# A second DMA issuer for the diagonal blocks of the key products, and three buffers instead of two

## The diff under test

The stores of the diagonal blocks for the second value head move from SyncE's queue to GpSimd's, four for each slot, with semaphores of their own. The buffer of copied products gets a third copy, and ScalarE and the loads of lanes wait for both sets of stores. The scratch `step` of the solve is laid over `decay`, so the scan that writes `decay` waits for the solve of the group before; both are VectorE's.

```diff
-    STORES = 1 + QUADS * GROUPS
+    STORES = 1 + QUADS
+    RINGK = 3
...
-        kkS = sb("key_kkS", [P, 2, WIDE])
+        kkS = sb("key_kkS", [P, RINGK, WIDE])
...
-        step = sb("lane_step", [P, MOST, (QUAD // 2) * (QUAD // 2 - 1)])
+        step = decay[:, :, :, :].rearrange("p h i j -> p h (i j)")
...
                 def store_products(q):
                     h, c = divmod(q, CHUNKS)
                     sp.wait_ge(kk_cp, q + 1)
-                    sp.dma_start(m.kk_dram[L][h, c], kkS[:, q % 2, :]).then_inc(kk_out[q % 2], 16)
+                    sp.dma_start(m.kk_dram[L][h, c], kkS[:, q % RINGK, :]).then_inc(kk_out[q % RINGK], 16)
                     for r in range(QUADS):
                         rows = slice(r * QUAD, (r + 1) * QUAD)
-                        own = by4(kkS[rows, q % 2, :])[:, :, rows]
-                        for g in range(GROUPS):
-                            lane = r * QUAD + (c * GROUPS + g) * BATCH
-                            sp.dma_start(m.own_dram[L][h, lane:lane + BATCH].rearrange("b i j -> i b j"),
-                                         own).then_inc(kk_out[q % 2], 16)
+                        own = by4(kkS[rows, q % RINGK, :])[:, :, rows]
+                        lane = r * QUAD + c * GROUPS * BATCH
+                        sp.dma_start(m.own_dram[L][h, lane:lane + BATCH].rearrange("b i j -> i b j"),
+                                     own).then_inc(kk_out[q % RINGK], 16)

                 def load_lanes(h):
-                    for par in range(2):
-                        sp.wait_ge(kk_out[par], 16 * STORES * (h + 1) * CHUNKS // 2)
+                    for i in range(RINGK):
+                        sp.wait_ge(kk_out[i], 16 * STORES * len(range(i, (h + 1) * CHUNKS, RINGK)))
+                        sp.wait_ge(own_out[i], 16 * QUADS * len(range(i, (h + 1) * CHUNKS, RINGK)))
...
                 def copy_products(q):
                     act.wait_ge(kk_mm, q + 1)
-                    if q >= 2:
-                        act.wait_ge(kk_out[q % 2], 16 * STORES * (q // 2))
-                    nc.scalar.activation(kkS[:, q % 2, :], kk[:, q % 2, :], ACT.Copy).then_inc(kk_cp, 1)
+                    if q >= RINGK:
+                        act.wait_ge(kk_out[q % RINGK], 16 * STORES * (q // RINGK))
+                        act.wait_ge(own_out[q % RINGK], 16 * QUADS * (q // RINGK))
+                    nc.scalar.activation(kkS[:, q % RINGK, :], kk[:, q % 2, :], ACT.Copy).then_inc(kk_cp, 1)
...
                     dve.wait_ge(gains_ok, last_of[k] + 1)
+                    if k >= 1:
+                        dve.wait_ge(solve, STEPS * k)
...
+            @block.gpsimd
+            def _(pool):
+                for q in range(SLOTS):
+                    h, c = divmod(q, CHUNKS)
+                    pool.wait_ge(kk_cp, q + 1)
+                    for r in range(QUADS):
+                        rows = slice(r * QUAD, (r + 1) * QUAD)
+                        lane = r * QUAD + (c * GROUPS + 1) * BATCH
+                        pool.dma_start(m.own_dram[L][h, lane:lane + BATCH].rearrange("b i j -> i b j"),
+                                       by4(kkS[rows, q % RINGK, :])[:, :, rows]).then_inc(own_out[q % RINGK], 16)
```

More of the change, by code:

```diff
@@ L328, in key_blocks @@
             "gains_ok", "lane_cleared", "prep", "solve", "tt_ok", "minus_ok"))
-        k_out, kk_out, t_out, tt_out = by_parity("k_out"), by_parity("kk_out"), by_parity("t_out"), sem("tt_out")
+        k_out, t_out, tt_out = by_parity("k_out"), by_parity("t_out"), sem("tt_out")
+        kk_out = [sem(f"kk_out_{i}") for i in range(RINGK)]
+        own_out = [sem(f"own_out_{i}") for i in range(RINGK)]
         bank = lambda b: slice(b * P, (b + 1) * P)
```

## The program it belongs to

```python
mixed = silu(causal_conv(x @ W_qkv, conv_w))      # 4 taps, per channel
q, k, v = split(mixed)                            # 16 key heads, 32 value heads, 128 wide
k = l2norm(k); q = l2norm(q) * DK ** -0.5         # each key head serves two value heads
def step(S, inp):
    qt, kt, vt, gt, bt = inp
    S = S * exp(gt)
    u = (vt - kt @ S) * bt
    S = S + outer(kt, u)
    return S, qt @ S
```

## Baseline

| what | value |
|---|---|
| time, median of 3 runs | 4951.69 us (4949.87 to 4952.98) |
| profiled execution's own time | 4951.72 us |
| its span | 4949.9 us |
| TensorE matmuls, weight loads | 90%, 74% of the span |
| VectorE, ScalarE, GpSimd | 78%, 61%, 14% of the span |
| keys' stage, first to last copy of products | 298.2 to 683 us in layer 0, and again up to 3102.2 us in layer 1 |

### Profiler output for the unedited kernel

How to read it: one execution, slowest core, us unless ns; L and a number is a source line. 1 busy time by engine, 2 the same in 40 slices (tenths; PEclk the granted TensorE clock), 3 DMA queues, 4 the chain that set the end, 5 groups by cost and what they waited for, 6 DMA issues and landing times. The chain is left out here.

```text
span 4949.9 us, 93402 instructions
## 1 busy us (share of the span) xinstructions
PE 4443.0 (90%) x32596; PEld 3643.5 (74%) x32596; DVE 3852.1 (78%) x8126; ACT 2999.4 (61%) x9834; POOL 692.1 (14%) x740
## 2 busy tenths in 40 slices
PE   5899937999999999999969988299999999999998
PEld 3577736888888888888845877188888888887887
DVE  6838887888888888888841587788888888888886
ACT  1145526777777777777611555366666676767665
POOL 0000001122121221212200000021212122221211
PEclk8999968999999999999969999599999999999999
DMA  1035543222232222222200555322222222222222
GB/s 56 28 96 158 166 123 92 77 82 75 79 87 72 80 71 85 80 77 80 61 30 15 144 165 166 100 77 77 83 73 79 72 81 74 80 76 80 71 80 63
DMA packets 637757, 422.56 MB, mean 85 GB/s; under 512 B 458344, under 2 KB 533656, under 8 KB 636846
## 3 DMA queue, kind: packets, MB, share of 16 engines
q1 hardware_dynamic: 637294, 416.62, 29.2%
HBM read 296.24 MB, written 120.16 MB: 84 GB/s over the span
## 5 line engine op out<-in xcount | busy, mean ns | idle before, releaser
L1204 DVE SCALAR_TENSOR_TENSOR conv_l<-mix_l,taps_l,conv_l 128x512 f32<-128x512 f32 x1152 | 865.0, 751 | 270.3 <-ACT conv_l L1031 243.0
L837 PE MATMUL pj_l<-x_high,w_high_l 128*128 128x512 f32 x1280 | 588.2, 460 | 160.3 <-ACT w_high_l L1040 160.3
L837 PE MATMUL pj_l<-x_high,w_low_l 128*128 128x512 f32 x1280 | 521.1, 407 | 41.8 <-DVE W_l L1292 41.8
L837 PE MATMUL pj_l<-x_low,w_high_l 128*128 128x512 f32 x1280 | 512.5, 400 | 0.0
L1406 POOL TENSOR_TENSOR fac_l<-den_l,powers 128x4 f32<-128x4 f32 x256 | 258.0, 1008 | 1783.7 <-DVE den_l L1327 1779.8
L1005 PE MATMUL gb_l<-wo_l,gT_l 128*128 128x256 f32 x2048 | 478.7, 384 | 0.0
L1172 ACT ACTIVATE Z_l<-gb_l 128x128 f32<-128x128 f32 x1024 | 267.9, 289 | 307.1 <-PE gb_l L996 307.1
L1005 PEld LDWEIGHTS gb_l<-wo_l,gT_l 128*128 128x128 f32 x2048 | 372.6, 190 | 67.8 <-ACT Z_l L1172 24.4
L1337 DVE SCALAR_TENSOR_TENSOR x<-gb_l,fac_l,x 128x256 f32<-128x256 f32 x1024 | 413.0, 477 | 9.0
L837 PEld LDWEIGHTS pj_l<-x_high,w_high_l 128*128 128x128 f32 x1280 | 241.6, 189 | 231.3 <-ACT w_high_l L1040 160.9
L1163 ACT ACTIVATE y_l<-gb_l 128x512 f32<-128x512 f32 x256 | 153.2, 598 | 397.8 <-PE gb_l L969 393.1
(11 more groups left out here) (203 smaller groups left out, 10449.0 us busy)
## 6 DMA issues: line engine op xcount, KB each, us to landing
rows_l<-rows_dram SPq DMA_DIRECT2D x128, 1024.0 KB, 5.5
k_dram<-kT_l SPq DMA_DIRECT2D x128, 256.0 KB, 2.3
kk_dram<-key_kkS_l SPq DMA_DIRECT2D x128, 256.0 KB, 2.4
kq_l<-k_dram SPq DMA_DIRECT2D x128, 256.0 KB, 3.2
kkS_l<-kk_dram SPq DMA_DIRECT2D x128, 256.0 KB, 5.7
w_raw_l<-in_wx SPq DMA_DIRECT2D x32, 640.0 KB
own_dram<-key_kkS_l SPq DMA_DIRECT2D x1024, 16.0 KB, 1.7
lane_k_l<-own_dram SPq DMA_DIRECT2D x32, 512.0 KB, 4.4
```

The costliest lines, as they stand in the source:

```text
L837: ins = nc.tensor.matmul(pj_bank(c, t), wt[:, k, t, :], xt[:, k, :, at], start=(k == 0 and n == 0), stop=(k == KD - 1 and n == 2))
L1204: ins = nc.vector.scalar_tensor_tensor(out, mix[:, t, :, i:i + P], wt(i), out, ALU.mult, ALU.add)
```

## Measured

Run time went down by 1.5%.

The changed kernel took 4878.19 us (median, 4877.72 to 4881.88) against 4951.65 us before: a ratio of 0.9852, 95% interval 0.9837 to 0.9867, or 73.5 us less. The profiled execution's span fell from 4949.9 to 4875.9 us.

What follows compares the result with a forecast made beforehand. SyncE's queue was taken to bound the keys' stage once solved blocks are stored. A gain of 79 us in both layers, less some 12 us, from 4951.65 us gave 4885 us, range 4865 to 5000.

Steps and rivals of the forecast that it cites:

- SyncE's queue binds the stage once solved blocks are stored: Keys' stage: eight block issues take SyncE 3.81 us, 6.42 behind solved blocks' stores, making slots 6.28 us instead of 5.44.
- the third buffer lets ScalarE run ahead: Keys' stage, copies of products: the change lets ScalarE run one slot further ahead; no separate gain given.
- a slot falls to TensorE's 5.44 us: Keys' stage: with about 1.9 us a slot off SyncE, TensorE's 5.44 us should bind, down from 6.28 us.
- 79 us could be gained: Keys' stages: about 47 slots of each layer gain 0.84 us, 39 us a layer, 79 us in both.
- some 12 us stay behind: Taken off the gain: bursts still hold up the keys' two-buffer stores, and SyncE waits for GpSimd's stores before loading lanes.
- 41 us of VectorE for two heads: Keys' stage: VectorE follows TensorE, its busy time about 41 us for two heads against TensorE's 8 x 5.44 = 43.5 us.
- GpSimd might need about 2 us for a store: Keys' stage: by itself or held up by VectorE, 8 us slots, about 5155 us; chance of any slower result 0.31.

## Looking back

### Why the prediction was right

The main cause: in the keys' stage SyncE's queue was full. It spent 3.81 us of a slot (one key head and one chunk) on eight issues of diagonal blocks, and 6.42 us behind the stores of solved blocks, so that a slot took 6.28 us on average where TensorE needs 5.4 us. From 449.5 to 650.3 us, 32 slots, the issues on SyncE's timeline add up to 175.6 us, the pauses of under 0.06 us between them to 14.1 us and the waits for stores to land before a load of lanes to 10.4 us: 0.7 of 200.8 us are left. After the change the same 32 slots take 178.6 us, with 113.3 us of issues. Halving the block issues is the whole gain. GpSimd as second issuer with two buffers took 4878.72 us, and four stores of twice the size on SyncE alone took 4875.18 us, against 4950.51 us before; three buffers with all issues on SyncE took 4950.77 us. 4885 us were forecast and 4878.19 us measured.

At rest the queue was not over: the ten issues of a slot, from 611.27 to 616.03 us before the change, take 4.8 us. The loads of lanes, with the waits ahead of them and the slower issues behind them, put it just over: from the load at 345.14 us to the second one after it at 389.74 us, eight slots take 5.6 us each. The stores of solved blocks, the first at 401.91 us, bring it to 6.28 us.

Point by point:

- That SyncE's queue binds the stage once solved blocks are stored: right, and shown by the two kernels with half its block issues, however they were halved. The queue was over a little sooner, as said above, but TensorE, busy for 49.37 of 50 us up to 390 us, did not feel it yet. TensorE's lower clock did not hold the stage, since a full queue leaves TensorE waiting at either level; with three buffers alone the granted clock from 390 to 640 us was 0.97 in place of 0.94, and the time was the same.
- That the third buffer lets ScalarE run ahead, as part of the gain: it adds nothing. With it alone ScalarE's wait moved from the block stores (60.7 us) to the key stores (93.6 us); without it, beside GpSimd's issues, the block stores cost 5.9 us of waiting.
- That a slot falls to TensorE's 5.44 us: nearly. Undisturbed, the copies of products start 5.37 to 5.39 us apart. From 390 to 640 us a slot takes 5.56 us. What is left is a small rest of TensorE's wait for ScalarE, seen in the timeline after the change, once for each two heads:

```profile
518.41 4.05 ACT L523 ACTIVATE lane_tt_l<-lane_t_l 128x1024 f32<-128x1024 f32 x2
522.34 2.02 ACT L515 ACTIVATE gains_l<-gain_l 128x1024 f32<-128x1024 f32 x2
524.24 0.61 ACT L488 ACTIVATE p_high_l<-pk_l 128x512 fp32r<-128x512 f32 x1
```

```profile
524.90 0.50 PE L429 MATMUL pk_l<-p_high_l,minus_eye_l 128*128 128x512 f32 x1 [1.38 <-ACT p_high_l L488]
```

  ScalarE transposes solved blocks and spreads gains for 5.8 us in one piece, the next copy comes late, and TensorE stands for 1.38 us. Before the change it stood at the same place for 5.97 us, since ScalarE came to this piece late by its waits for block stores:

```profile
428.24 0.60 ACT L505 ACTIVATE key_kkS_l<-key_kk_l 128x512 f32<-128x512 f32 x1 [2.87 <-DMA own_dram<-key_kkS_l]
```

```profile
436.12 0.79 PE L426 MATMUL pk_l<-p_high_l,minus_eye_l 128*128 128x512 f32 x1 [5.97 <-ACT p_high_l L485]
```

- That 79 us could be gained and some 12 us stay behind: the products came 82.8 us sooner in the two layers, and 8.0 us of it went into longer tails, the stretch from the last copy to the next stage's first load. The forecast put the 12 us down to the key stores' two buffers and to SyncE's wait for GpSimd's stores, and neither shows: ScalarE no longer waits for key stores at all, and the kernel with half the issues on SyncE alone, which has no stores of GpSimd to wait for, has stages of 431.4 and 431.6 us against 431.9. That the size came out near is luck. The trace shows what is lost at the end of the stage, where VectorE solves. Its first instruction on the lanes of two heads, for the last two that are solved together in the kernel before, and for three in the kernel after (idle before in brackets):

```profile
672.37 0.22 DVE L591 TENSOR_SCALAR lane_n_l<-lane_k_l 128x64 f32<-128x64 f32 x1 [7.97 <-DMA lane_k_l<-own_dram]
```

```profile
551.02 0.22 DVE L595 TENSOR_SCALAR lane_n_l<-lane_k_l 128x64 f32<-128x64 f32 x1 [0.97 <-DMA lane_k_l<-own_dram]
...
596.19 0.22 DVE L595 TENSOR_SCALAR lane_n_l<-lane_k_l 128x64 f32<-128x64 f32 x1 [2.01 <-DMA lane_k_l<-own_dram]
...
639.85 0.22 DVE L595 TENSOR_SCALAR lane_n_l<-lane_k_l 128x64 f32<-128x64 f32 x1 [0.87 <-DMA lane_k_l<-own_dram]
```

  From the solve of these last two heads (672.37 us before, 639.85 us after) it is 76.4 us to the next stage's first load before and 76.2 us after, so VectorE's solves and what hangs on them set the end of the stage. The solve starts when its lanes have landed, 7.6 us before the last copy of products then and 3.3 us before it now, since the last four copies now follow within 14.0 us and not 25.7. So the tail of layer 0 grew by 4.2 us because the last copies come sooner than VectorE can use them.

  VectorE has little to spare ahead of that, too. Before the change it waited 4.7 to 8.2 us for these loads in layer 0, now at most 3.1 us. The forecast counted 41 us of VectorE for two heads, busy time alone; from 414.80 to 639.85 us it takes 45.0 us for each two heads, of which 1.7 us is waiting, so its own need is 43.3 us, level with TensorE's 8 x 5.38 = 43.0 us. That shorter solves would shorten the tail was not tried.
- That GpSimd might need about 2 us for a store, for a slower kernel of some 5155 us: it did not happen. A store took it 0.55 us, 2.18 us for a slot's four, with VectorE busy 91% of the time beside it, and the mean of 512 was 0.58 us. VectorE does hold GpSimd up, as the forecast feared, but only in one long instruction of a solve: nine of the 512 stores took 1.0 to 2.6 us, each until 0.12 us behind it, and GpSimd has 3.2 us to spare in most slots.

The Trainium skill, "DMA: Bandwidth & Descriptors", section "Issuing engines are not separate DMA queues", says that issuing from several engines saves the issuing sequencer's time only, and that this is usually small beside the transfer. The runs agree with the first half, as half the issues on one engine gained as much as two engines did. For a single store they agree with the second as well, 0.48 us of issue against 1.7 us to landing; but eight issues in a row held the queue for 3.81 us, and this time was worth 1.5% of the kernel.

### What to carry to other kernels

Treat a DMA queue as an engine: add up its issues for one turn of the loop, with the slow ones behind large transfers and its own waits for landings, and compare the sum with the busiest compute engine's. Where the queue was over, fewer and larger issues or a second issuer gave the time back; another buffer only moved the wait to the next buffer that the same queue serves. Before a second bound is called clear, count its need between two of its starts, not by its busy time: here VectorE's 41 us were 43.3 us, which left nothing over against TensorE's 43.0 us.

### What the runs showed of the hardware that was not expected

- The time of an issue on SyncE hardly depended on its size: 433 ns (median) for 16 KB in runs of 128 bytes, 457 ns for 32 KB in the same runs.
- Stores of solved blocks slowed the issues behind them in SyncE's queue: eight took 6.42 us rather than 3.81, four took 4.88 us rather than 2.12 with half of the block stores gone to GpSimd, and four of twice the size 5.22 us rather than 1.96, though not all of this can be told apart from the other stores in the queue.
- GpSimd's issue was as cheap as SyncE's, 0.55 us against 0.48, beside a VectorE that was busy 228 of 250 us. The Trainium skill, "SBUF — State Buffer", section "Who interferes with whom", says that VectorE's two-port modes lock GpSimd's descriptor writing out, that tensor_tensor has no such mode and that tensor_scalar can have one. The trace agrees as far as it goes: none of the 325 issues that ran beside the tensor_tensor steps of the solve took over 0.56 us, and all nine issues of over 0.9 us ended 0.12 us behind the long tensor_scalar of the solve, as did all twelve in the kernel with GpSimd's issues and two buffers. In which mode that instruction ran the trace does not show. Beside these there are four pauses of 2.5 us between issues, 10.1 us in all, that the profile puts down to nothing; their cause is open.
- Outside the keys' stages the profiled execution lost 1.4 us net: layer 0's stage began 5.1 us later (284.14 us against 279.05), and the stretches behind gained 3.7 us. The code ahead of that stage is the same. The kernel with half the issues on SyncE began at 279.21 us, the two others at 284.31 and 283.91 us; why is open.
